# Value products that move 102 columns instead of 17, in a two-block vision tower

## The chip, the cores and the metric

The kernel runs on one core of a Trainium2 chip. The metric is the device time of one launch in microseconds, taken several times; each comparison goes by the median. The profile shown is of one further execution.

## The reference

64 images of 3 x 84 x 84 become 64 x 26 tokens (25 positions and a class token) of width 192: a stem convolution, a deformable convolution, then two blocks and a routed expert layer. Cut to what matters:

```python
h = tokens(x)                                    # (64, 26, 192)
h = h + L0_attn(layernorm(h))                    # 12 heads of 16, q and k normalised per head
h = h + L0_ffn(layernorm(h))                     # quantised, 192 -> 768 -> 192
h = h + L1_attn(layernorm(h))                    # 12 heads of 16, relative positions
h = h + L1_ffn(layernorm(h))                     # one of 8 experts for each token
# in both attentions:
attn = softmax(scores)                           # per head, 26 x 26
out = einsum('bhnm,bhmd->bhnd', attn, v)         # the weighted value product
```

## The kernel before, in words

**Tiles.** Four images make a tile of TT = 104 tokens; there are NT = 16 tiles. Attention is worked out for all 104 x 104 pairs of a tile, with a mask that zeroes the pairs of different images.

**Stages.** The patch stage (stem, offsets, deformable sampling) fills h for all tiles. The block stage follows. Then come the router with its scatter of tokens into slots, and the expert stage, a loop over 20 slots of 128 tokens.

**The block stage** is one loop written out by hand, `for i in range(-LEAD, NT + LAG)`, the same on each engine. In a round i, the first block works on tile a = i with its preparation for tiles a + 1 to a + 4, the feed-forward on q = i - 1 and p = i - 2, and the second block on b = i - 6 with its preparation for b + 1 to b + 4. The first rounds hold the first block alone and the last rounds the second alone. Each engine runs its list strictly in order and waits on semaphores (`after(pe, name, n)`). SyncE's queue moves the relative scores out and back in each round, and loads 576 KB of expert weights in every second one.

**TensorE's list in a round** (names of functions): turn_tokens0; weighted0 and scores0 in turn (6 heads, scores, 6 heads, scores); turn_tokens1; turn_quant; queries_keys0; turn_heads; turn_qk0; hidden; values0; project_hidden; project0; turn_qk1 (transposes of the queries at L789, then of the keys at L800, which wait for the keys spread by POOL at L506); turn_probs (L816); scores1 (L827); weighted1 (L838); queries_keys1 (L850); turn_heads; values1 (L858); project1 (L864).

**The weighted value product.** For each tile, layer and head one product: the stationary operand is the transposed probabilities (104 x 104), the moving operand is `va`, 104 rows of 16 values and a column of ones, 17 columns. Its 17 output columns are the head's outputs and the sum of its probabilities; 12 heads take 204 of the 512 columns of a PSUM bank, bank 3 in the first layer and bank 0 in the second. A float32 product is two matmul records in the profile, each with its own weight load. Each product has `start=True`: it writes over what lies there. DVE then takes the reciprocal of the 12 sums (`divide`, L1485) and multiplies (L1486), having waited for `o_ready`, which the last head's matmul raises. The same banks are used, before and after, by other steps of the round (transposed probabilities, turned heads and projection in bank 3, the first block's queries and keys and the second block's projection in bank 0), and the waits at the head of weighted0 and weighted1 cover the whole bank.

Of the kernel before, what the change touches and what calls it, by code (L numbers as in the profile page):

```python
# [26 lines left out]
TT = IPT * TOK  # L27
# [6 lines left out]
H, DH = 12, 16  # L34
# [12 lines left out]
def view(ap, dims, off=0, whole=False):  # L47


    return bass.AP(ap.tensor, ap.offset + off, ([] if whole else [list(ap.ap[0])]) + [list(d) for d in dims])  # L50


def build(nc, io, out):
    ctx = ExitStack()
    with ctx:
        def sb(name, shape, dt=F32, scope=ctx):
            return scope.enter_context(nc.sbuf_tensor(name, shape, dt))
# [5 lines left out]
        bank = [psum[:, i, :] for i in range(8)]  # L63
# [91 lines left out]
        va = [a2(f"va{l}_", [TT, H, DH + 1]) for l in range(2)]  # L155
# [11 lines left out]
        pT0 = a2("pT0_", [TT, H, TT])  # L167
# [18 lines left out]
        pT = sb("pT", [TT, H, TT], scope=blk)  # L186
# [96 lines left out]
        qk_ps = [bank[0][:TT, 0:2 * D], bank[1][:TT, 0:2 * D]]  # L283
        v_ps = [bank[2][:TT, 0:D], bank[2][:TT, 0:D]]
        o_ps = [bank[3][:TT, 0:H * (DH + 1)], bank[0][:TT, 0:H * (DH + 1)]]
        oT_ps = bank[3][:KC, 0:2 * TT]
        proj_ps = [bank[3][:TT, 0:D], bank[0][:TT, 0:D]]
        xqT_ps = bank[1][:KC, :].bitcast(BF16)[:, 4 * TT:6 * TT]
# [36 lines left out]
        def after(eng, done, n):  # L325

            if n > 0:
                eng.wait_ge(S[done], min(n, NT))
# [227 lines left out]
        def _(pe):  # L556
            mm = nc.tensor.matmul
# [106 lines left out]
            def turn_tokens0(t):  # L664
# [6 lines left out]
                    m = tr(xT_ps[0][:, c * TT:(c + 1) * TT], xn[0][t % 2][:, c * KC:(c + 1) * KC], ident[:TT, :TT])  # L671
                m.then_inc(S["xT_tr0"], 1)

            def weighted0(t, c):

                if c == 0:
                    after(pe, "exp_ready", t + 1)
                    after(pe, "v_evac0", t + 1)
                    after(pe, "hattn0", t)
                    after(pe, "oT_evac1", t - 6)  # L680
                for hd in range(6 * c, 6 * c + 6):
                    m = mm(o_ps[0][:, hd * (DH + 1):(hd + 1) * (DH + 1)], pT0[t % 2][:, 3 * (hd % 4) + hd // 4, :], va[0][t % 2][:, hd, :],  # L682
                           start=True, stop=True)
                if c == 1:
                    m.then_inc(S["o_ready0"], 1)
# [145 lines left out]
            def weighted1(t):  # L831

                pe.wait_ge(S["pT_evac"], 3 * t + 3)
                after(pe, "v_evac1", t + 1)
                after(pe, "qx_ready0", t + 10)
                after(pe, "hattn1", t)
                for hd in range(H):
                    m = mm(o_ps[1][:, hd * (DH + 1):(hd + 1) * (DH + 1)], pT[:, 6 * (hd % 2) + hd // 2, :], va[1][t % 2][:, hd, :],  # L838
                           start=True, stop=True)
                m.then_inc(S["o_ready1"], 1)  # L840

# [29 lines left out]
            for i in range(-LEAD, NT + LAG):  # L871
# [5 lines left out]
                for c in range(3):  # L877
                    if has(a) and c < 2:
                        weighted0(a, c)
                    if has(a + 1):  # L880
                        scores0(a + 1, c)
# [26 lines left out]
                if has(b):  # L908
                    weighted1(b)
# [32 lines left out]
            for c in range(2):  # L942
                m = mm(bank[2][:TT, c * NT * E:(c + 1) * NT * E], tri[:, c, :], hot[:], start=True, stop=True)
# [828 lines left out]
```

## Time and profile before

| | |
|---|---|
| median of 3 runs | 1004.4 us (997.81 to 1020.68) |
| the profiled execution | 1001.63 us, span 999.8 us |
| TensorE busy with matmuls | 864.3 us, 86% |
| TensorE busy with weight loads | 651.1 us, 65% |
| DVE, ACT, POOL busy | 60%, 51%, 25% |
| mean granted TensorE clock | 0.848 |
| block stage | about 400 to 823 us |
| router, scatter and first slots | to about 885 us |

The granted clock is given as a share of TensorE's full speed of 2.4 GHz; it has two levels, 1.00 and 0.50, and a share between them is a mean over a stretch. Rows of stretches give the busy time of each engine with the number of its instructions in brackets. In rows of single groups the time is that from the start of the first to the end of the last, where they follow each other without a gap.

### The profile page before, as it was taken

How to read it: one execution, taken by the hardware profiler on the slowest of the kernel's cores; microseconds unless marked ns; L12 is line 12 of the kernel's file. 1: busy time of each engine (PE TensorE's matmuls, PEld its weight loads, DVE VectorE, ACT ScalarE, POOL GpSimd, SP SyncE). 2: the span in 40 equal slices, each digit the busy share in tenths (PEclk: the TensorE clock that was granted, in tenths of full speed). 3: DMA queues.
4: the chain of work that ended last, by engine and by line, in shares of the span. 5: the costliest groups of instructions: out<-in, count | busy, mean ns of one | idle time of the engine just before them, and what ended most of it. 6: DMA issues, size and time to landing. Idle time of an engine off the chain costs nothing.

```text
span 999.8 us, 16389 instructions
## 1 busy us (share of the span) xinstructions
PE 864.3 (86%) x5956; PEld 651.1 (65%) x5957; DVE 597.9 (60%) x1358; ACT 514.4 (51%) x948; POOL 252.9 (25%) x269
## 2 busy tenths in 40 slices
PE   4699999999999978798889999999988876089997
PEld 3356555556665645477677777878877766079996
DVE  6799989999999993534555454444454324123322
ACT  2567747687767650235666665655574522012221
POOL 1321111113111120125645433431221101601111
PEclk9999989999999999566788787867677755589999
DMA  7001300040000000000112111111111114321210
GB/s 218 18 18 31 75 17 17 18 175 17 18 19 15 2 2 2 15 24 26 29 38 46 26 41 45 37 30 37 46 26 37 32 19 187 96 56 45 59 57 1
DMA packets 38204, 42.90 MB, mean 43 GB/s; under 512 B 27546, under 2 KB 31223, under 8 KB 37923
## 3 DMA queue, kind: packets, MB, share of 16 engines
q1 hardware_dynamic: 35860, 37.83, 14.1%
q0 software_dynamic: 1984, 3.85, 1.3%
q8 instruction: 46, 0.75, 0.3%
q10 hardware_dynamic: 288, 0.25, 0.1%
q14 instruction: 26, 0.21, 0.1%
HBM read 31.71 MB, written 14.64 MB: 46 GB/s over the span
## 4 chain that ended last, share of the span: by engine, by line
PE 74%; DVE 9%; issue 4%; ACT 4%; POOL 3%; DMA 1%; POOLq 0%; DVEq 0%; ACTq 0%
PE psum L601 15%; PE psum L962 6%; PE psum L612 6%; PE psum L838 4%; PE psum L973 4%; PE psum L725 4%; PE psum L682 4%; PE psum L577 3%; PE psum L850 3%; PE psum L566 2%; PE psum L827 2%; PE psum L816 2%; PE psum L696 2%; DVE wmapT L1299 2%; POOL slots_in L543 2%
## 5 line engine op out<-in xcount | busy, mean ns | idle before, releaser
L601 PE MATMUL psum<-wmapT,hpix 126*96 126x400 f32 x512 | 191.9, 515 | 1.3 <-DVE samp L1306 1.3
L1299 DVE TENSOR_TENSOR wmapT<-wmapT,tentx 126x800 f32<-126x800 f32 (+1 forms) x128 | 135.3, 1057 | 6.6
L1024 ACT ACTIVATE wmapT<-pall,pixneg 126x800 f32<-126x800 f32 (+1 forms) x128 | 119.2, 956 | 20.1 <-POOL pall L437 19.7
L601 PEld LDWEIGHTS psum<-wmapT,hpix 126*96 126x96 f32 x512 | 79.9, 165 | 73.0 <-issue 71.1
L437 POOL PARTITION_BROADCAST pall<-prowx x16 | 32.1, 2009 | 284.6 <-issue 247.4
L1290 DVE TENSOR_SCALAR wmapT<-wmapT 126x800 f32<-126x800 f32 (+1 forms) x128 | 82.9, 648 | 1.5 <-ACT wmapT L1024 0.6
L612 PE MATMUL psum<-wdcn,samp 128*104 128x192 f32 x384 | 67.6, 334 | 11.0 <-issue 10.6
L1222 ACT ACTIVATE hT<-psum 128x768 f32<-128x768 f32 x20 | 16.2, 812 | 114.8 <-PE psum L962 114.8
L612 PEld LDWEIGHTS psum<-wdcn,samp 128*104 128x104 f32 x384 | 62.8, 173 | 14.9 <-issue 14.6
L962 PE MATMUL psum<-xgT,w1s 96*128 96x128 f32 x480 | 58.2, 282 | 0.1
L962 PEld LDWEIGHTS psum<-xgT,w1s 96*128 96x128 f32 x480 | 56.3, 196 | 2.5 <-issue 2.0
L577 PE MATMUL psum<-ident,hpix 126*96 126x126 f32 (+1 forms) x256 | 47.1, 295 | 11.3 <-DVE hpix L1322 11.3
L566 PEld LDWEIGHTS psum<-wstem,xcol 49*126 49x126 f32 x512 | 34.8, 208 | 31.2 <-issue 16.7
L566 PE MATMUL psum<-wstem,xcol 49*126 49x96 f32 x512 | 40.4, 303 | 14.3 <-DVE wstem L1259 11.1
L577 PEld LDWEIGHTS psum<-ident,hpix 126*96 126x96 f32 (+1 forms) x256 | 28.5, 132 | 34.8 <-issue 17.5
L488 POOL TENSOR_TENSOR hroot<-hvar,mhalfs 104x24 f32<-104x24 f32 x12 | 50.1, 4179 | 0.9
L682 PE MATMUL psum<-va,pT 104*104 104x17 f32 x384 | 48.4, 268 | 0.9 <-DVE h L1443 0.9
L682 PEld LDWEIGHTS psum<-va,pT 104*104 104x104 f32 x384 | 46.9, 205 | 3.3 <-issue 2.0
L1650 DVE COPY w1s<-w 97x1536 f32 x22 | 21.0, 960 | 45.9 <-PE psum L962 45.0
L725 PE MATMUL psum<-wqkv,xT 96*104 96x384 f32 (+1 forms) x64 | 42.8, 819 | 4.5 <-DVE qkp L1502 4.0
L549 POOL DMA_INDIRECT out<-yo,yrow x20 | 19.5, 974 | 102.6 <-DVE yo L1674 102.6
L838 PE MATMUL psum<-va,pT 104*104 104x17 f32 x384 | 44.0, 261 | 1.2 <-ACT pT L1092 1.2
(231 smaller groups left out, 1698.9 us busy)
## 6 DMA issues: line engine op xcount, KB each, us to landing
w<-in_e_w SPq DMA_DIRECT2D x16, 576.0 KB
xcol<-in_xcol SPq DMA_DIRECT2D x32, 189.0 KB, 3.4
rel_scratch<-se SPq DMA_DIRECT2D x16, 375.4 KB
slots_in<-in_empty SPq DMA_DIRECT2D x1, 3860.0 KB
xg<-slots_in SPq DMA_DIRECT2D x20, 193.0 KB, 2.4
rel<-rel_scratch SPq DMA_DIRECT2D x64, 31.7 KB
wdcn<-in_dcn_w SPq DMA_DIRECT2D x1, 1152.0 KB
raw<-in_f_w SPq DMA_DIRECT2D x2, 576.0 KB, 8.4
```

The source lines that it names most:

```text
L488: g.tensor_tensor(hroot[t % 2][:], hvar[t % 2][:], mhalfs[:], ALU.pow).then_inc(S["hr_ready"], 1)
L566: m = mm(stem_ps[r][:PK, k * C1:(k + 1) * C1], xcol[t % 2][64 * r:64 * r + 49, c, k * PK:(k + 1) * PK], wstem[64 * r:64 * r + 49, :], star ...
L577: m = nc.tensor.transpose(bank[b % 2][:C1, k * PK:k * PK + n], hpix[t % 3][:n, b, k, :], ident[:n, :n])
L601: m = mm(samp_ps[b % 2][:C1, 0:TAPS * POS], hpix[t % 3][:, b, k, :], wmapT[t % 2][:, k, b, :, :], start=(k == 0), stop=(k == NK - 1))
L612: m = mm(dcn_ps, view(samp[:, k, 0, 0:1], [[1, TT]]), wdcn[:, k, :], start=(k == 0), stop=(k == SLOTS - 1))
L682: m = mm(o_ps[0][:, hd * (DH + 1):(hd + 1) * (DH + 1)], pT0[t % 2][:, 3 * (hd % 4) + hd // 4, :], va[0][t % 2][:, hd, :], start=True, stop ...
L725: m = mm(qk_ps[0], xT[0][t % 2][0:KC + c, c, :], wqkv[0][0:KC + c, c, 0:2 * D], start=(c == 0), stop=(c == 1))
L838: m = mm(o_ps[1][:, hd * (DH + 1):(hd + 1) * (DH + 1)], pT[:, 6 * (hd % 2) + hd // 2, :], va[1][t % 2][:, hd, :], start=True, stop=True)
L962: m = mm(bank[4 * u + 1 + k // 3][:, (k % 3) * 128:(k % 3 + 1) * 128], w1s[u][0:KC + c, c, k * 128:(k + 1) * 128], xgT[u][0:KC + c, c, :], ...
L1024: nc.scalar.activation(wmapT[t % 2][:n, k, b, :, :], pall[t % 2][:n, 0, b, :, :], ACT.Abs, bias=pixneg[:n, 1 + k:2 + k]).then_inc(absy_rea ...
L1290: v.tensor_scalar(w, w, 1.0, 1.0, ALU.min, ALU.subtract).then_inc(tenty_ready, 1)
L1299: v.tensor_tensor(w, w, tentx[:n, b, :, :], ALU.mult).then_inc(map_ready, 1)
```

## The change

Each product of the two value steps now moves its 17 columns six times over (an access pattern with a step of 0 over six copies) and writes 6 x 17 = 102 output columns, from its own head's place on. The copies fall on the places of the next five heads, which their own products then write over, in order; behind head 11 the copies reach columns 204 to 288 of the bank, which nothing reads. The number of matmuls, their weights, the waits and the results are the same.

```diff
         o_ps = [bank[3][:TT, 0:H * (DH + 1)], bank[0][:TT, 0:H * (DH + 1)]]
+        o_bank, SPILL = [bank[3], bank[0]], 6
...
+            def spilled(l, hd):
+
+                return o_bank[l][:TT, hd * (DH + 1):(hd + SPILL) * (DH + 1)]
+
             def weighted0(t, c):
...
                 for hd in range(6 * c, 6 * c + 6):
-                    m = mm(o_ps[0][:, hd * (DH + 1):(hd + 1) * (DH + 1)], pT0[t % 2][:, 3 * (hd % 4) + hd // 4, :], va[0][t % 2][:, hd, :],
+                    m = mm(spilled(0, hd), pT0[t % 2][:, 3 * (hd % 4) + hd // 4, :], view(va[0][t % 2][:, hd, :], [[0, SPILL], [1, DH + 1]]),
                            start=True, stop=True)
...
                 for hd in range(H):
-                    m = mm(o_ps[1][:, hd * (DH + 1):(hd + 1) * (DH + 1)], pT[:, 6 * (hd % 2) + hd // 2, :], va[1][t % 2][:, hd, :],
+                    m = mm(spilled(1, hd), pT[:, 6 * (hd % 2) + hd // 2, :], view(va[1][t % 2][:, hd, :], [[0, SPILL], [1, DH + 1]]),
                            start=True, stop=True)
```

## Rows read from the trace of the kernel before

**Rows 1.** The page, busy shares and 40 slices: TensorE and its granted clock.

```profile
PE 864.3 (86%) x5956; PEld 651.1 (65%) x5957; DVE 597.9 (60%) x1358; ACT 514.4 (51%) x948; POOL 252.9 (25%) x269
...
PEclk9999989999999999566788787867677755589999
```

**Rows 2.** The page, the chain that ended last: shares by line.

```profile
PE psum L601 15%; PE psum L962 6%; PE psum L612 6%; PE psum L838 4%; PE psum L973 4%; PE psum L725 4%; PE psum L682 4%; PE psum L577 3%; PE psum L850 3%; PE psum L566 2%; PE psum L827 2%; PE psum L816 2%; PE psum L696 2%; DVE wmapT L1299 2%
```

**Rows 3.** Stretches: length, busy PE, PEld, DVE, ACT, POOL, granted clock, DMA, GB/s.

```profile
133.70:375.90 242.20, 232.71 (x1457) 142.97 (x1456) 226.32 (x386) 166.92 (x298) 48.34 (x25) 1.00 0.10 31
...
423.60:499.70 76.10, 67.30 (x479) 53.49 (x478) 34.66 (x113) 39.76 (x76) 36.31 (x43) 0.69 0.10 25
499.70:703.10 203.40, 189.33 (x1554) 157.78 (x1553) 100.58 (x295) 128.19 (x252) 79.86 (x94) 0.79 0.17 38
703.10:741.00 37.90, 35.91 (x294) 31.76 (x294) 18.64 (x56) 23.71 (x46) 6.81 (x13) 0.72 0.16 41
741.00:817.00 76.00, 63.16 (x436) 53.32 (x434) 28.63 (x84) 38.50 (x79) 9.21 (x11) 0.71 0.15 30
```

**Rows 4.** Short stretches at and behind a value product, and at transposes.

```profile
553.50:556.80 3.30, 3.30 (x43) 3.11 (x42) 1.09 (x5) 1.65 (x3) 0.74 (x2) 1.00 0.11 27
557.00:560.20 3.20, 3.20 (x10) 1.99 (x9) 1.15 (x3) 0.67 (x2) 0.83 (x1) 0.50 0.35 92
560.40:563.60 3.20, 3.20 (x36) 2.87 (x35) 2.76 (x13) 3.05 (x6) 1.28 (x3) 1.00 0.26 33
...
765.10:768.40 3.30, 3.30 (x21) 3.12 (x19) 1.44 (x4) 1.08 (x2) 0.60 (x1) 0.50 0.00 0
768.60:771.80 3.20, 3.20 (x45) 2.98 (x44) 1.41 (x5) 1.96 (x3) 0.74 (x2) 1.00 0.02 5
```

**Rows 5.** The page, costliest groups: the two value products.

```profile
L682 PE MATMUL psum<-va,pT 104*104 104x17 f32 x384 | 48.4, 268 | 0.9 <-DVE h L1443 0.9
...
L838 PE MATMUL psum<-va,pT 104*104 104x17 f32 x384 | 44.0, 261 | 1.2 <-ACT pT L1092 1.2
```

**Rows 6.** Order of time on PE: start, us, group (weights rows*columns, moved), idle before.

```profile
522.08 1.50 PE L725 MATMUL psum<-wqkv,xT 96*104 96x384 f32 x4
...
524.68 0.86 PE L762 MATMUL psum<-wqkv,xT 96*104 96x192 f32 x4
...
526.54 0.70 PE L789 MATMUL psum<-ident,qx 104*128 104x104 f32 x6
528.74 0.73 PE L800 MATMUL psum<-ident,kx 104*128 104x104 f32 x6 [1.50 <-issue]
...
554.23 2.37 PE L838 MATMUL psum<-va,pT 104*104 104x17 f32 x24
556.45 2.47 PE L850 MATMUL psum<-wqkv,xT 96*104 96x384 f32 x4
...
806.53 4.34 PE L838 MATMUL psum<-va,pT 104*104 104x17 f32 x24 [0.61 <-ACT pT L1092]
```

**Rows 7.** Order of time on PE, expert stage: 128 weight columns, 128 moved.

```profile
883.76 4.23 PE L962 MATMUL psum<-xgT,w1s 97*128 97x128 f32 x33
```

**Rows 8.** Stretches: three whole rounds of the block loop with both blocks in them.

```profile
518.50:537.50 19.00, 17.25 (x180) 14.77 (x179) 11.09 (x32) 14.59 (x30) 10.48 (x12) 1.00 0.33 76
537.50:561.20 23.70, 22.14 (x180) 18.07 (x179) 11.94 (x37) 14.63 (x30) 9.77 (x12) 0.78 0.15 27
...
630.20:655.40 25.20, 23.45 (x180) 19.94 (x180) 11.85 (x37) 15.35 (x30) 9.62 (x12) 0.74 0.15 27
```

**Rows 9.** Stretches: two early rounds, the first block alone.

```profile
450.50:464.70 14.20, 12.71 (x90) 10.42 (x88) 5.61 (x19) 8.67 (x16) 7.38 (x7) 0.64 0.03 5
464.70:478.70 14.00, 12.74 (x96) 9.51 (x97) 6.61 (x23) 9.02 (x17) 8.62 (x11) 0.76 0.14 40
```

**Rows 10.** Short stretches with TensorE waiting, each right before a fall of the clock.

```profile
638.80:642.10 3.30, 1.59 (x16) 1.26 (x14) 1.43 (x6) 2.66 (x9) 3.22 (x4) 1.00 0.00 0
...
758.40:761.60 3.20, 0.18 (x3) 0.01 (x1) 1.39 (x2) 3.19 (x7) 1.28 (x1) 1.00 0.34 41
```

## The prediction

> **What bounds the kernel now.** I read the busy shares and the 40 slices first. TensorE is busy for 86% of a span of 999.8 us, and the line of its granted clock shows where it is not at full speed: the slices of 9 hold until about 400 us, then digits between 5 and 8 run to about 875 us, then 9 returns [rows 1]. The chain of waits that ended last runs on TensorE for 74% of the span, with both value products, L682 and L838, at 4% each [rows 2]. The table by stage splits this: the patch stage runs at 1.00 over 242.2 us, while the four stretches of the block stage (423.6 to 817.0 us) run at 0.69, 0.79, 0.72 and 0.71 [rows 3]. TensorE is busy for 189.33 of 203.40 us in the long middle one, so there its speed sets the pace; in the last, 741 to 817, it is busy for only 63.16 of 76.00 [rows 3]. The granted clock has two levels, 1.2 GHz (0.50) and 2.4 GHz (1.00), so a stretch at share c has spent 2 x (1 - c) of its time at the low one. I call that its cold time: 47.2, 85.4, 21.2 and 44.1 us, 198 us in all.
>
> **What the clock follows.** At 553.5 us TensorE is busy without a gap, 3.30 of 3.30 us, with 43 matmuls, of which the 24 of a value product take 2.37 us [rows 4, 6], and its weight loads are busy for 3.11; the next row stands at 0.50 [rows 4]. In that next row ten matmuls fill the time, wide ones of the queries, keys and values with 384 moved columns [rows 6] or 192 each and two transposes, and the row after is back at 1.00 [rows 4]. At 765.1 us 21 instructions, mostly transposes that move 104 columns each, also bring it back [rows 4]. So what the clock answers to is not TensorE being occupied but columns being moved, and a value product moves 17 behind each load of 104 weight columns. It is the sparsest thing that TensorE does here for 2 us at a time, twice in each round.
>
> **Part 1, the value products themselves.** 32 products (16 tiles, two layers) of 12 heads, two matmuls each: 384 records on each line [rows 5], 768 in all, each going from 17 to 102 moved columns. Their number, weights and semaphores stay. Today 24 of them take 2.37 us at the high clock, the last one 0.24 us of it, so one starts every 0.093 us; at the low clock it is 4.34 us, one every 0.174 [rows 6]. What do 102 columns need? Four matmuls of 384 columns take 1.50 us and four of 192 take 0.86, so a column costs 0.64 / (4 x 192) us = 0.83 ns at the high clock [rows 6]; 102 of them are 85 ns, twice that (170) at the low clock. Both fit in the 93 and 174 ns that pass anyway. Two rows near it agree: six transposes that move 104 columns over 128 weight columns take 0.70 us, 0.089 each [rows 6], and of the matmuls with 128 weight columns and 128 moved ones 33 take 4.23 us, about 0.12 each, far below the sum of two such passes one after the other [rows 7]. I take nothing for the columns. The bounds: below, nothing is gained in an instruction by itself; above, if none of the 85 new columns hid behind the loads, 85 x 0.83 = 71 ns each, 768 x 0.071 = 54 us at the high clock. The cover is the weight load of the next head; the last head of each product has none, and it ends 0.07 us later: 32 x 0.07 = 2 us, for VectorE's reciprocal (L1485) waits on it, while TensorE goes on.
>
> The copies of head 11 reach column 289 of a bank of 512. They land in the same bank that already had to be free for the product, in columns that nothing reads before it is written again, so no wait is added and no queue is passed. No DMA, and nothing on SP, POOL, ACT or DVE, changes.
>
> **Part 2, the clock.** With 85 of 93 ns filled, a value product becomes as dense as the wide matmuls at 557.0 us, and the fall behind it should not come. What that is worth I read from whole rounds of the block loop, which hold the same work: 19.00 us at 1.00, 23.70 at 0.78 (10.4 cold), 25.20 at 0.74 (13.1 cold) [rows 8]. So (23.7 - 19.0) / 10.4 = 0.45 and 6.2 / 13.1 = 0.47: each cold microsecond that goes gives back 0.45. In the first rounds it does not. There 14.20 us at 0.64 stand beside 14.00 us at 0.76: 0.2 us for 3.4 less cold [rows 9], as the round follows the normalisation chain (squares, head roots on POOL, the next tile's statistics). I take 0.1 there.
>
> - 423.6 to 499.7: 47.2 x 0.1 = 5 us.
> - 499.7 to 703.1: 85.4 x 0.45 = 38 us.
> - 703.1 to 741.0: 21.2 x 0.45 = 10 us.
> - 741.0 to 817.0: 44.1 x 0.45 = 20 us if all of it went. Here falls come with TensorE waiting: at 758.4 it is busy for 0.18 of 3.20 us, the wait being for the second layer's evacuations [rows 10]. I take half, 10 us.
>
> That is 63 us. **What is late next** takes a part back. In a round at full clock TensorE is idle for 19.00 - 17.25 = 1.75 us [rows 8], 1.50 of it ahead of the key transposes, L800 [rows 6], which wait for POOL to spread the keys. Once, at 638.8, that idle time fell so that the clock dropped with no value product near, TensorE being busy for 1.59 of 3.30 us [rows 10]. I let this happen in a third of the ten rounds between 499.7 and 741, with 6.8 us cold each time, twice the length of the stretch at 557.0 [rows 4]: 3.3 x 6.8 x 0.45 = 10 us. After the 2 us of part 1: 63 - 10 - 2 = **51 us**. The stretches behind 817 us (router, scatter, experts) only move forward.
>
> The profiled execution took 1001.6 us (span 999.8), so the forecast on it is 950.6. The median shown is 1004.4, 2.8 above; I predict **951 us**.
>
> **The rivals.**
> *Partial gain.* Another engine becomes the bound. For it: ACT is busy 14.59 of the 19.00 us of the fast round [rows 8], and that round stood alone between slower ones, so its producers may have run ahead. If repeated rounds settle at 21 us, the middle gives 8 x (23.9 - 21) = 23 us, with 3 in 703 to 741 and 4 behind: 30 us, 972. Against it: TensorE is idle only 1.75 us in that round, and a slower partner would show as more.
> *No answer of the clock.* It follows something that copies don't change, or the product's repeated read does not reach the array as six. Then the rows of the loop stay and only the 2 us of part 1 come: 1004 to 1006. Rows 4 speak against it. A page's rule leads there too: the Trainium skill, "TensorE: Matmul & The Clock Gate" (HAM oscillation), says that the clock falls through idle gaps between bursts of matmuls, and asks for TensorE to be kept busy. By that rule alone a stretch without a gap would never have fallen and the change would bring nothing; the trace does not agree, with 3.30 of 3.30 us busy ahead of a fall [rows 4].
> *Slower.* The added columns don't hide behind the weight loads (place: L682 and L838; price: up to 54 us at the high clock, 109 at the low one). With the clock gained this only cancels it, 951 + 54 = 1005. It ends slower by over 2% only if the clock does not answer as well: 1004 + 768 x 0.1 = 1081 in full. The point from which it decides is (20 + 51) / 768 = 92 ns more per matmul with the clock's gain, 26 ns without it. Rows 6 and 7, where 104 and 128 columns ride at the pace of the loads, speak against it.
>
> **How the numbers follow.** Forecast 0.71; partial gain 0.13; no answer 0.11; slower or cancelled 0.05. A change of 2% is 20 us, about what a measurement of this kernel can tell from none, its three runs spreading from 998 to 1021. The forecast's own range: below, the first stretch at 0.2 (9), then 38, 10 and the whole 20 of the end with no later fall, 77 us, so 926; above, double the later falls and nothing from either end, 38 + 10 - 20 - 2 = 26, so 978. The partial case lies inside or just above; I put the range at 926 to 982. Faster by over 2%: nearly all of the forecast and most of the partial case, 0.82. Within 2%: no answer, a rest of the partial case and the cancelled one, 0.14. Slower: 0.04.
>
> **What would show it.** In the changed kernel: 24 value matmuls still 2.3 to 2.4 us at the high clock (part 1 wrong if 3 or more); the granted clock of the middle stretch at 0.9 or above, with rows of a value product followed by 1.00 (part 2); rounds of 19 to 20 us there (above 21 is the partial case); first rounds still near 13 to 14 us; the remaining low stretches next to the waits of L800 and L864, not behind L682 or L838. If the middle stays near 0.79, the reading of rows 4 was wrong.

## The result

The changed kernel takes 955.5 us (median of 4 runs, 952.96 to 966.25), the kernel before, timed beside it, 1007.0 us. The ratio is 0.9538, with a 95% interval of 0.9424 to 0.9652: faster by some 46 to 51 us. The ratio goes by fast runs alone, here without the 1020.68 of the kernel before, and so lies nearer to 1 than the quotient of the two medians. The forecast was 951. The profiled execution took 955.36 us, with a span of 953.6 and a mean granted clock of 0.911 (before 0.848).

### The profile page after: what moved, and what is told of

Its sections match the earlier page's. It is cut to its first block, busy times and chain, and to the rows that moved or that the text cites. A ratio compares the mean times of both kernels' runs of the same rounds, so it can differ in the third digit from the quotient of the medians.

```text
span 953.6 us, 16389 instructions
## 1 busy us (share of the span) xinstructions
PE 808.0 (85%) x5956; PEld 607.4 (64%) x5957; DVE 599.5 (63%) x1358; ACT 512.4 (54%) x948; POOL 253.1 (27%) x269
## 4 chain that ended last, share of the span: by engine, by line
PE 72%; DVE 12%; ACT 5%; issue 5%; POOL 3%; DMA 2%; SPq 0%; POOLq 0%; DVEq 0%; ACTq 0%
PE psum L602 16%; PE psum L967 6%; PE psum L613 6%; PE psum L978 4%; PE psum L843 4%; PE psum L687 4%; PE psum L578 3%; PE psum L730 3%; PE psum L567 3%; DVE wmapT L1304 3%; PE psum L832 3%; PE psum L855 2%; PE psum L821 2%; POOL slots_in L544 2%; DVE wmapT L1295 1%
## 5 line engine op out<-in xcount | busy, mean ns | idle before, releaser
L602 PEld LDWEIGHTS psum<-wmapT,hpix 126*96 126x96 f32 x512 | 79.8, 165 | 73.1 <-issue 71.2
L438 POOL PARTITION_BROADCAST pall<-prowx x16 | 30.1, 1882 | 283.8 <-issue 247.3
L843 PE MATMUL psum<-va,pT 104*104 104x102 f32 x384 | 46.7, 287 | 1.2 <-ACT pT L1097 1.2
L843 PEld LDWEIGHTS psum<-va,pT 104*104 104x104 f32 x384 | 43.8, 200 | 3.0 <-ACT pT L1097 1.8
L687 PE MATMUL psum<-va,pT 104*104 104x102 f32 x384 | 43.9, 265 | 1.8 <-DVE h L1448 1.8
L999 ACT ACTIVATE leak<-psum 126x384 f32<-126x384 f32 x64 | 27.9, 487 | 31.7 <-PE psum L567 31.4
```

The source lines that it names most:

```text
L602: m = mm(samp_ps[b % 2][:C1, 0:TAPS * POS], hpix[t % 3][:, b, k, :], wmapT[t % 2][:, k, b, :, :], start=(k == 0), stop=(k == NK - 1))
L687: m = mm(spilled(0, hd), pT0[t % 2][:, 3 * (hd % 4) + hd // 4, :], view(va[0][t % 2][:, hd, :], [[0, SPILL], [1, DH + 1]]), start=True, st ...
L843: m = mm(spilled(1, hd), pT[:, 6 * (hd % 2) + hd // 2, :], view(va[1][t % 2][:, hd, :], [[0, SPILL], [1, DH + 1]]), start=True, stop=True)
```

## The profile after

Busy shares, granted clock in 40 slices, and the second layer's value product among the costliest groups, from the page of the changed kernel (its lines stand one to five further down than before; L687 and L843 are the value products):

```profile
PE 808.0 (85%) x5956; PEld 607.4 (64%) x5957; DVE 599.5 (63%) x1358; ACT 512.4 (54%) x948; POOL 253.1 (27%) x269
...
PEclk9999989999999999877998989998988865589999
...
L843 PE MATMUL psum<-va,pT 104*104 104x102 f32 x384 | 46.7, 287 | 1.2 <-ACT pT L1097 1.2
```

As many instructions as in [rows 1], 56 us less of TensorE time. The digits of 5 to 8 in the slices from 400 to 800 us have become 7 to 9, while those of the patch stage, the router (5) and the experts stand.

The stages, as stretches of the changed kernel (length; busy PE, PEld, DVE, ACT, POOL; granted clock; DMA; GB/s): the first five rounds, the nine rounds that correspond to 499.7 to 703.1 before, and the rest to the last value product.

```profile
421.70:489.90 68.20, 55.77 (x479) 44.49 (x478) 35.83 (x120) 39.60 (x76) 36.33 (x43) 0.85 0.11 28
489.90:668.10 178.20, 160.51 (x1555) 136.33 (x1554) 99.06 (x295) 126.90 (x252) 80.27 (x94) 0.94 0.20 43
668.10:770.60 102.50, 83.80 (x728) 71.58 (x726) 47.68 (x141) 61.93 (x125) 16.52 (x25) 0.87 0.18 37
```

Against [rows 3]: 76.1 has become 68.2 (7.9 us less), 203.4 has become 178.2 (25.2 less), and 37.9 + 76.0 = 113.9 has become 102.5 (11.4 less). The first value product starts 1.9 us sooner; together that is 46.4 us, the 46.2 by which the span is shorter. What comes behind 817.0 took 182.8 us before and takes 183.0 after 770.6.

A value product and what follows it, in the order of time on TensorE and as two short stretches; then, from the last rounds, one at the low clock:

```profile
542.09 2.44 PE L843 MATMUL psum<-va,pT 104*104 104x102 f32 x24
544.38 1.46 PE L855 MATMUL psum<-wqkv,xT 96*104 96x384 f32 x4
...
770.57 4.28 PE L843 MATMUL psum<-va,pT 104*104 104x102 f32 x24 [0.61 <-ACT pT L1097]
```

```profile
541.70:545.00 3.30, 3.30 (x37) 2.94 (x35) 0.98 (x6) 1.55 (x2) 0.74 (x2) 1.00 0.19 41
545.10:548.40 3.30, 3.30 (x26) 2.70 (x25) 2.23 (x6) 2.23 (x5) 1.49 (x1) 1.00 0.34 84
```

Where 553.5 to 556.8 in [rows 4] had the fall to 0.50 behind it, the same work now leaves the clock at 1.00. The 24 matmuls take 2.44 us in place of 2.37 [rows 6], which is the 0.07 us by which the last one is longer, and the next step starts 2.29 us after the product's start where it was 2.22 (554.23 to 556.45 in [rows 6]); at the low clock the 24 take 4.28 in place of 4.34. Six times the columns cost nothing but the end of the last.

Two whole rounds of the changed kernel:

```profile
528.20:547.40 19.20, 17.45 (x180) 14.83 (x179) 11.44 (x36) 14.54 (x30) 9.41 (x12) 1.00 0.14 29
547.40:569.70 22.30, 20.55 (x181) 17.75 (x179) 11.45 (x36) 14.67 (x30) 9.44 (x12) 0.85 0.27 56
```

The first is as the fast round of [rows 8]. The second holds one of the falls that are left; its 6.7 cold us cost 3.1, 0.46 each.

In the kernel before the clock falls 22 times in the block stage. In the 3.3 us ahead of the fall (the length of the short stretches here) 17 of them have twelve or more matmuls of a value product, and twelve of these have no pause of TensorE. In the changed kernel nine falls are left, three of them in the nine middle rounds. None has twelve such matmuls ahead of it, and ahead of each TensorE is busy for at most 1.9 of the 3.3 us.

## Experiments

All were compared with the kernel before on their own chip; ratios have 95% intervals, and the change itself stands at 0.9538 [0.9424, 0.9652].

### One layer at a time

```diff
 e1_first_layer: in weighted1, o_ps[1][:, hd * 17:(hd + 1) * 17] and va[1][t % 2][:, hd, :] as before
 e2_second_layer: in weighted0, o_ps[0][:, hd * 17:(hd + 1) * 17] and va[0][t % 2][:, hd, :] as before
```

> Six copies in the first layer's value products alone, the second layer's 17 columns as before. Theory (a value product lets the clock fall because it moves few columns): the falls behind the second layer's products come back and cost about half of the gain: 975 to 990 us, granted clock near 0.88, and each low stretch of the middle rounds begins within or right behind L843's counterpart, none behind the first layer's. Rival (one dense product in a round is enough to hold the clock): 960 or less. Rival (the gain does not come through the clock): time and clock don't go together over these runs.

> Six copies in the second layer's value products alone. Theory: the first rounds, which hold the first layer alone, are as slow as before (76 us for the first five, 68 with the full change), and the falls behind the first layer's products come back: 975 to 990 us. The two halves' gains add up to the whole 51 or more, as either fall alone costs a recovery. Rival (one dense product is enough): 960 or less, together with the run for the first layer.

Measured: the first layer alone 982.69 us, ratio 0.976 [0.9623, 0.9897]; the second alone 976.09, ratio 0.9716 [0.9605, 0.9827]. The profiled executions have a clock of 0.882 and 0.883. By the ratios the two halves save 2.4% and 2.8%, 5.2% together, and the whole change saves 4.6%. The first five rounds take 68.2 us with the first layer wide, as in the change, and 73.1 with it narrow, not quite the 76 that was expected. Stretches around a fall, first with six copies in the first layer alone (the 24 narrow products of the second stand in the first row), then with the second layer alone (the first layer's stand in the first row):

```profile
589.60:592.90 3.30, 3.30 (x28) 2.83 (x29) 0.74 (x4) 1.24 (x2) 0.74 (x2) 1.00 0.30 66
593.00:596.20 3.20, 3.20 (x12) 2.69 (x11) 1.65 (x2) 1.75 (x4) 1.49 (x1) 0.50 0.32 63
596.40:599.60 3.20, 3.20 (x46) 2.90 (x48) 2.63 (x13) 2.46 (x6) 1.50 (x3) 1.00 0.10 15
```

```profile
598.60:601.90 3.30, 3.30 (x51) 3.08 (x48) 3.03 (x15) 3.08 (x6) 1.68 (x4) 1.00 0.07 11
602.10:608.70 6.60, 6.60 (x32) 5.04 (x32) 2.29 (x6) 4.28 (x7) 2.10 (x3) 0.50 0.00 0
```

TensorE never pauses in these rows, and the clock falls right behind the product that was left narrow. Of the sixteen falls of the block stage with the first layer wide, ten come behind twelve or more of the second layer's narrow matmuls and none behind as many of the first's; with the second layer wide, eleven of eighteen come behind twelve or more of the first layer's and none behind as many of the second's. Four of the eleven have TensorE waiting for half a microsecond or more as well. The others have few of either ahead of them (nine at most), and TensorE waiting. One dense product in a round is not enough, and within the intervals the two parts add up.

### How many copies

```diff
-        o_bank, SPILL = [bank[3], bank[0]], 6
+        o_bank, SPILL = [bank[3], bank[0]], 3      # e3_three_copies; 12 in e4_twelve_copies
```

> Three copies, 51 columns, in both layers. Theory: half of the density. Few falls behind the products, but after a fall from waiting the products do not bring the clock back, so low stretches last longer: 958 to 975 us. A rival by which any added column counts fully gives 955; one by which only a full stream counts gives 990 or more.

Measured: 985.05 us, ratio 0.981 [0.9747, 0.9874], outside the 958 to 975 expected, at a clock of 0.872. The mechanism was as expected and its size was not. Three neighbouring stretches:

```profile
560.30:583.60 23.30, 19.79 (x202) 16.87 (x201) 13.38 (x42) 18.09 (x40) 13.54 (x15) 1.00 0.20 49
583.80:607.50 23.70, 23.70 (x135) 19.49 (x134) 9.11 (x29) 9.09 (x18) 3.93 (x7) 0.50 0.11 22
607.70:628.00 20.30, 18.64 (x196) 16.09 (x194) 11.35 (x35) 15.73 (x31) 9.94 (x12) 1.00 0.25 57
```

With 51 columns the clock stays up through a whole round and more, value products in it, but once a wait has brought it down, it does not come back for 23.7 us, with TensorE busy throughout. The second layer's product stands in that stretch, 24 matmuls in 4.40 us, and leaves the clock low. In the profiled change each of the three falls of the middle rounds lasts 6.8 us, and two of them end within that product, which there has 102 columns. The width is not all of it: in e7_wide_logits below, whose block stage is that of the change, a fall at 499.9 us lasts 20.5 us, across both halves of the first layer's product with 102 columns each.

```profile
499.90:520.30 20.40, 19.89 (x116) 15.41 (x114) 8.04 (x22) 10.45 (x19) 8.88 (x12) 0.50 0.13 26
```

What left the clock up did not bring it back, and the runs do not show what does in every case.

> Twelve copies, 204 columns, in both layers: more than the next head's weight load can cover. Theory: one matmul starts every 204 x 0.83 = 0.170 us at the high clock in place of 0.092, 24 of them take about 4.1 us in place of 2.4, so 768 x 0.078 = 60 us more TensorE time, of which the late rounds hide some: 995 to 1015 us at a clock of 0.92 or more. Rival (columns are never hidden, each costs its 0.83 ns also in the change): then the step from 6 to 12 copies costs 54 us but the 24 products of the change would already be longer than before, which they are not. If copies over the same place cost nothing at all: 955.

Measured: 1015.24 us, ratio 1.0116 [1.0076, 1.0156], at the upper end of the range expected. At the high clock, from the order of time on TensorE:

```profile
579.89 4.43 PE L843 MATMUL psum<-va,pT 104*104 104x204 f32 x24
```

With 0.4 us for the last one, (4.43 - 0.4) / 23 = 0.175 us for each, near the 0.170 of 204 x 0.83 ns; the clock is high (0.929 over the span, the highest so far), and the kernel is nonetheless 60 us slower than with six copies. So columns are free up to the next head's weight load, and at 204 the product goes by its columns.

### Zeros in place of copies

```diff
-        va = [a2(f"va{l}_", [TT, H, DH + 1]) for l in range(2)]
+        SPILL = 6
+        va = [a2(f"va{l}_", [TT, H, SPILL * (DH + 1)]) for l in range(2)]
...
-                    g.memset(va[l][u][:], 1.0).then_inc(S["vz_clear"], 1)
+                    g.memset(va[l][u][:, :, 0:DH + 1], 1.0).then_inc(S["vz_clear"], 1)
+                    g.memset(va[l][u][:, :, DH + 1:], 0.0).then_inc(S["vz_clear"], 1)
...
-    view(va[l][t % 2][:, hd, :], [[0, SPILL], [1, DH + 1]])     # the moving operand, both layers
+    va[l][t % 2][:, hd, :]
```

> As the change, but the 85 added columns are zeros: va has 102 places per head, of which 17 are the values and the ones and the rest is set to zero once; the results are unchanged, as the next heads write over the zeros. Theory (the clock goes by columns moved, whatever they hold): 950 to 962 us at a granted clock near 0.91, as the change. Rival (the clock goes by the array's switching, so that copies of live data were needed): 1000 to 1010 at 0.85.

Measured: 970.23 us (956.94 to 971.31), ratio 0.9571 [0.9496, 0.9646], mean clock 0.897. The rival (1000 to 1010 at 0.85) is out: zeros do nearly all that copies do. The median lies above the range expected, one execution of the four took 956.94 at a clock of 0.913, and the interval overlaps that of the change, so whether zeros count a little less is open; some 3 us are the longer filling of `va` on POOL, the first value product starting at 424.5 us in place of 421.7.

### The router's logits

```diff
-                    m = mm(bank[1][:TT, E * t:E * t + E], mxT[k][0:KC + c, c, :], wr[0:KC + c, c, :],
+                    m = mm(bank[1][:TT, E * t:E * t + 12 * E], mxT[k][0:KC + c, c, :], view(wr[0:KC + c, c, :], [[0, 12], [1, E]]),
```

> The change, and the router's logits (32 products, 64 matmuls of 8 columns, in a stretch that stands at 0.50 from end to end) move their 8 columns twelve times, 96 in all. Theory: that stretch of 14 us becomes dense enough for the clock to rise a few us after its start, and ends 4 to 6 us sooner: about 950 us. Rival (the transposes between them and the waits for ACT's copies keep it low): 955, the stretch 14 us at 0.50.

Measured: 957.17 us, ratio 0.9504 [0.9444, 0.9563], nothing gained. The stretch as it ran:

```profile
786.70:790.00 3.30, 3.30 (x22) 3.30 (x21) 2.93 (x10) 1.23 (x4) 0.00 (x0) 0.50 1.03 423
...
796.80:801.40 4.60, 4.60 (x33) 4.44 (x31) 0.00 (x0) 1.36 (x4) 0.00 (x0) 0.63 0.00 0
```

TensorE and its weight loads are busy throughout, and the clock rises only near the end of the stretch. Neither side of the expectation had this: there is no wait. 96 columns under 104 weight columns, with transposes of 104 between, did not bring the clock back for 13 us, while in the kernel before 21 instructions, mostly transposes of 104 columns, did so at 765.1 [rows 4]. By the number of moved columns the two stretches are alike, so moved columns alone do not say when the clock comes back. Which of the other differences counts is open.

### Filling the waits

Three products of 192 columns ahead of the key transposes, first behind TensorE's waits for bank 2, then ahead of them. `idle_columns(place, n)` issues n products that move 192 columns behind a part of the identity as the stationary operand, and nothing reads what they write:

```diff
 e8_filled_key_wait, before the key transposes:
-                after(pe, "kx_ready", t + 1)
                 after(pe, "v_evac0", t + 7)
                 after(pe, "xT_evac0", t + 8)
                 after(pe, "v_evac1", t)
+                if t + 4 < NT:
+                    idle_columns(bank[2][:TT, 0:D], 3)
+                after(pe, "kx_ready", t + 1)
 e10_filled_before_wait, behind the query transposes:
+                if t + 4 < NT:
+                    m = idle_columns(bank[5][:TT, 3 * TT:3 * TT + D], 3)
                 m.then_inc(S["qT_tr1"], 1)
```

> The change, and ahead of the wait for the spread keys TensorE issues 3 products (6 matmuls of 192 columns, 1.0 us at the high clock) into the bank that the key transposes write next, in all rounds that have a first block too. Theory: the falls of the middle rounds that came with that wait (three of the seven that are left, 6.8 us low each) are gone, 3 x 6.8 x 0.45 = 9 us: 944 to 950 us, rounds of 19.2 us throughout. Rival (the fillers end after the keys are there and delay the round by as much): 955 to 965, rounds of 20 us at 1.00.

Measured: 959.98 us, ratio 0.9513 [0.9476, 0.955]. The rival held: no fall in the middle rounds, and seven of the nine 20.0 to 20.3 us long. The order of time on TensorE shows why, naming what [rows 6] left as "issue":

```profile
540.00 0.70 PE L798 MATMUL psum<-ident,qx 104*128 104x104 f32 x6
542.15 1.22 PE L735 MATMUL psum<-wqkv,ident 97*104 97x192 f32 x6 [1.46 <-ACT va L1103]
543.22 0.70 PE L811 MATMUL psum<-ident,kx 104*128 104x104 f32 x6
```

The fillers run after the idle 1.46 us, not in it: TensorE waits there for ACT's copy of the values (va), to have bank 2 free. In the changed kernel ACT comes to that copy only behind the GELU and its table load:

```profile
534.95 1.28 ACT L1140 ACT_TABLE_LOAD   x1
536.25 2.08 ACT L1140 ACTIVATE gel<-psum,fb,s 128x104 f32<-128x104 f32 x6
538.19 0.36 ACT L1097 ACTIVATE va<-psum 104x192 f32<-104x192 f32 x1
```

It ends at 538.55, and the key transposes begin at 538.65.

> The fillers of the previous run stood behind a wait that ends on ACT (its copy of the values, va) and lengthened each round by their 1.0 us. Here the same 3 products are issued ahead of that wait, behind the query transposes, into the free end of their second bank (columns 312 to 503), in rounds that have a first block. Theory (the wait of 1.5 us ends with ACT's copy whatever TensorE does before it, and the falls of the middle rounds come with it): rounds stay at 19.2 us, none of the middle falls: 940 to 948 us. Rival (the queries' copy, which now waits for the fillers, sets the round): rounds of 19.7 or more, 950 to 960.

Measured: 951.02 us, ratio 0.9482 [0.9426, 0.9537]. A round and the nine rounds of the middle:

```profile
529.90:549.10 19.20, 18.43 (x187) 15.70 (x185) 11.43 (x36) 14.54 (x30) 9.41 (x12) 1.00 0.14 29
494.00:663.40 169.40, 160.00 (x1608) 136.23 (x1607) 99.26 (x295) 126.55 (x252) 80.02 (x94) 1.00 0.20 45
```

Here the fillers stand inside the wait, which shrinks to 0.5 us, and the rounds keep their 19.2. The middle runs at 1.00 from end to end and takes 169.4 where the change takes 178.2 (both from the first layer's value product of one tile to that of the tile nine further on). That is 8.8 us for three falls, the 9 expected, and 0.41 for each of their 21.4 cold us. The median is only 4.5 us below the change's, which the intervals can't tell apart: in the profiled execution the first five rounds took 72.9 us at 0.77, where the change took 68.2 at 0.85. Half of that at least is not the fillers' doing, as e9_filled_late_wait below, which has none there, took 70.7.

```diff
 e9_filled_late_wait, the last six rounds:
             def project1(t):
+                if t + 6 >= NT:
+                    idle_columns(bank[0][:TT, 0:D], 5)
                 after(pe, "oT_evac1", t + 1)
```

> The change, and in the last six rounds, which hold the second block alone, TensorE issues 5 products (10 matmuls of 192 columns, 1.6 us) ahead of its wait for the turned heads. Theory of the forecast (half of what is low there is TensorE's own time): 943 to 950 us. Rival (these rounds follow ACT's softmax, table load and copies, so the clock there is worth next to nothing): 952 to 958, the low stretches fewer and the rounds as long as in the change (16 to 17 us, then 13, then 7 to 8).

Measured: 952.01 us, ratio 0.9432 [0.938, 0.9483]: the time is at the lower end of the rival's range, but the rounds are not as long as the rival had them. The late rounds as one stretch, then three of them and the last two, and behind the dots the same three and two in the change:

```profile
674.20:771.40 97.20, 83.22 (x777) 72.25 (x775) 47.70 (x141) 61.77 (x125) 16.55 (x25) 0.96 0.18 39
718.40:754.80 36.40, 33.42 (x302) 28.52 (x298) 17.09 (x49) 19.09 (x40) 6.54 (x8) 1.00 0.21 44
754.80:771.40 16.60, 13.47 (x112) 12.20 (x108) 4.39 (x17) 8.52 (x18) 0.00 (x0) 1.00 0.15 32
...
712.30:755.40 43.10, 36.06 (x270) 30.41 (x268) 17.08 (x49) 19.27 (x39) 6.53 (x8) 0.80 0.18 37
755.40:770.60 15.20, 11.43 (x92) 9.69 (x89) 4.40 (x17) 8.50 (x18) 0.00 (x0) 0.90 0.17 35
```

Cold time here is 2 x 0.04 x 97.2 = 8 us, against 2 x 0.13 x 102.5 = 27 in the change, and 5.3 us of length went with these 19: 0.28 for each cold microsecond, where the middle has 0.41. But that is net of what the fillers cost. In the three rounds 6.7 us went for 17.2 cold, 0.39 each; the last two are 1.4 us longer than in the change, with no cold time left.

### ACT's values ahead of its GELU

```diff
-                if has(q):
-                    gelu(q)
                 if has(a + 2):
                     values_out(0, a + 2)
+                if has(q):
+                    gelu(q)
```

> The change, and ACT copies the first block's values out of PSUM before the GELU (its table load and six pieces, 3.4 us) in place of after it. If the idle 1.5 us ahead of the key transposes is TensorE waiting for that copy, it shrinks to what the spread keys need, and 10 rounds of 19.2 us become 17.7 to 18.3 us: 938 to 948 us. If POOL's spread keys were what ended the wait, as the prediction had it, the wait stays at 1.5 us and the time at 953 to 960.

> The change with two steps added: ACT's values before the GELU, and the fillers of 1.6 us ahead of the wait for the turned heads in the last six rounds. If both gains are there and add up: the previous run less 3 to 5 us, 934 to 944.

> The kernel before, with 17 columns, and ACT's values before the GELU alone. If TensorE's own time at the low clock were what fills the round, the swap gives its 1.3 us a round here too: 990 to 996 us, with the clock below 0.87. Rival (without dense value products the falls of the clock take most of it back): 998 or more. A time under 985 would say that removing the idle time holds the clock nearly as well as the copies do.

Measured: with the change 985.25 us, ratio 0.9811 [0.9761, 0.9861]; with the late fillers as well 976.64, ratio 0.9725 [0.9681, 0.9769]; on the kernel before, with narrow products, 1029.16, ratio 1.0247 [1.0176, 1.0319]. The gains expected came in none of them, each being 32 us or more above its range; for the third the rival held (998 or more). With the change, from the order of time on TensorE, and three stretches, a whole round and two pieces around that wait and behind it:

```profile
568.88 0.70 PE L805 MATMUL psum<-ident,kx 104*128 104x104 f32 x6
569.41 0.52 PE L821 MATMUL psum<-ident,px 104*104 104x104 f32 x4
571.83 0.89 PE L821 MATMUL psum<-ident,px 104*104 104x104 f32 x8 [1.90 <-ACT qT L1097]
...
573.98 4.49 PE L843 MATMUL psum<-va,pT 104*104 104x102 f32 x24
```

```profile
582.50:606.40 23.90, 22.00 (x181) 18.72 (x179) 11.48 (x36) 14.61 (x30) 10.12 (x12) 0.79 0.11 23
570.40:573.70 3.30, 1.87 (x30) 1.76 (x32) 2.14 (x7) 2.99 (x8) 2.98 (x6) 1.00 0.51 154
573.90:580.50 6.60, 6.60 (x30) 5.38 (x29) 0.59 (x2) 0.98 (x2) 0.23 (x1) 0.50 0.33 72
```

The wait for the values is gone: the key transposes follow with no pause, so it was ACT's copy that ended it, and not POOL's spread keys. But ACT's GELU now comes ahead of the second layer's queries (qT), and four transposes later TensorE waits 1.90 us for those in place of 1.50 for the values. The new wait lies right before the scores, whose matmuls are narrow (77 columns), and there the clock falls in seven rounds running, from 549.9 to 689.8 us. The value product behind it then runs at the low clock, 4.49 us in place of 2.44, and four of the rounds of 19.2 us become 23.7 to 23.9, three 21.6 to 22.3. A wait 0.4 us longer and 2 us later cost 30 us, nearly all of it by the clock. That the narrow scores beside the wait are the reason is argued, not shown: the change's wait of 1.50 us brought the clock down in three of nine rounds and left it up in six, so where a wait falls counts as well, and no run here separates the two. With narrow products the same swap made the kernel slower than it was, its rounds mostly 27 to 29 us.

## Why the prediction was right, and where it missed

**The columns hide** (part 1): right. 24 matmuls take 2.44 and 4.28 us; the 2 us for the ends of the last heads is the right size, at 0.07 us each. With three, six and twelve copies 24 matmuls take 2.40, 2.44 and 4.43 us at the high clock: no cost, no cost and the full cost, as with a cover of the length of the weight load, which the prediction named.

**The clock follows columns, not occupation**: right for the falls, and shown by e1 and e2, which put them back at whichever product is narrow; the zeros (e5) show that the added columns need not hold data. For the way back up it is not enough: the router's stretch with wide logits (e7) has 13 us, without a pause, of 96 and 104 moved columns at 0.50, and there the cause stays open. The rule in the Trainium skill, "TensorE: Matmul & The Clock Gate" (HAM oscillation), that idle gaps between bursts bring the clock down, agrees with the falls that are left in the middle rounds, all of them at a wait, though the gaps that it describes are longer than the 1.50 us here: filling it removed them (e10). It does not agree with the falls in e1 and e2 at 3.30 of 3.30 us busy, as the profile counts busy time. Both kinds exist, and the change removes the second.

**0.45 us for each cold microsecond in whole rounds**: right for a round by itself (0.46 for that at 547.4), and a little high for the stretch. With no fall at all (e10) the nine middle rounds take 169.4, which is 34.0 less than before for 85.4 cold us: 0.40 each.

**The first rounds**: 5 us forecast, 7.9 measured.

**The middle**: 38 us, less the later falls. Three falls are left in its nine rounds, 21 us cold, as the forecast's third of the rounds at 6.8 us each. 85.4 - 21.4 = 64 cold us went for 25.2, which is 0.39 each; the forecast had 38.4 less nine tenths of the 10 for later falls, 29, for this stretch. The later falls cost the 9 that it gave them (8.8 by e10), so the 4 us that are missing lie in the price of the cold time, 34.0 in place of 38.4. Partial gain, the rival by which rounds would settle at 21, did not come.

**The end** is the term that was mis-sized. I had 10 us for 703.1 to 741.0 and 10 for 741.0 to 817.0, 20 in all, less a small part of the later falls; the two gave 11.4. 65 cold us became 27, so 38 went as planned, but at 0.30 each. My 0.45 came from rounds in which TensorE waits 1.75 us. These wait more, and for ACT. TensorE's own time fell by 99.07 - 83.80 = 15.3 us, 0.40 for each cold one, and 3.9 us of that went into longer waits, its idle time growing from 14.8 to 18.7. In the changed kernel, from 668 to 780 us, by the waits of TensorE:

```profile
PE psum L869 <- ACT oT L1097: 7.5, 5, 3.0
PE psum L722 <- DVE xq L1475: 2.8, 2, 2.1
PE psum L736 <- DVE o L1491: 2.4, 4, 0.7
PE psum L821 <- ACT qT L1097: 2.1, 2, 1.1
```

(in total, times, longest). The turned heads (L869) wait for ACT behind its softmax, 7.5 us where it was 5.8 before (L864), and the waits for the queries (L821) were not there before:

```profile
PE psum L864 <- ACT oT L1092: 5.8, 4, 3.0
```

In e9, which fills these waits, three rounds gave 0.39 for each cold us and the late rounds as a whole, with the cost of the fillers, 0.28.

**What is late next** named the right place and the wrong engine. The 1.50 us ahead of L800 end with ACT's copy of the values behind its GELU, not with POOL's keys. The number of falls from it, three, came out right all the same, by some luck: it was scaled from one such fall, and in e9 and e7, which are like the change there, the profiled executions have four. The partial-gain rival had the engine right, ACT.

The errors are +3 for the first rounds, -4 for the middle, -8 for the end, +2 for the earlier start, and +2 because the 2 us for the last heads, a term of its own in the sum, are already in the measured stages: -5, the difference of 950.6 and 955.4. That the sum came so close is in part luck, as these errors cancel, and as the first rounds alone took from 68.2 (the change) to 70.7 us (e9) in profiled executions of kernels that are alike there.

## What to carry to other kernels

When the granted clock sits between its levels with TensorE busy throughout, look for the sparsest run of matmuls (few moved columns behind a full weight load) and widen them up to what the next weight load covers, with copies or with zeros, into places that are written over or not read; half of the cover was not enough here, and beyond it columns cost. Price the clock by whole rounds at either level, and once for each kind of round, as the rate falls with the waits in it; when two traces are compared, cut both at the same instruction of the same tile. Treat a wait of TensorE as possibly much dearer than its length, next to sparse work above all: before moving a step on another engine to shorten one, ask which wait the move creates and what kind of matmuls stand around it.

## What the runs showed of the hardware that I had not expected

- The way up is not the way down: with 51 columns the clock held at 1.00 for 23.3 us and then stayed at 0.50 for 23.7 us with no pause. With 102, most falls in the middle lasted 6.8 us, but one lasted 20.5 (e7_wide_logits).
- Zero columns hold the clock nearly as well as live ones (0.897 over the span, against 0.911 for the change and 0.848 before).
- Exchanging a wait of 1.50 us for one of 1.90 us 2 us later cost up to 4.7 us in a round of 19.2, nearly all through the clock: 22.00 us of TensorE time in the round in place of 17.45.
